# Norm guards and quantization scales on GpSimd, an FFN kept in its rank-32 factors, fewer bias and penalty steps, new engine orders

### Which function is being tuned?

```python
def _layernorm(x, axis=-1, eps=1e-05):
    m = jnp.mean(x, axis=axis, keepdims=True)
    v = jnp.var(x, axis=axis, keepdims=True)
    return (x - m) / jnp.sqrt(v + eps)

def _L0_ffn_ref(x, U1, V1, b1, U2, V2, b2):        # U1 128x32, V1 32x512
    P = jnp.einsum('bsd,dr->bsr', x, U1)
    H = jax.nn.gelu(jnp.einsum('bsr,rf->bsf', P, V1) + b1)
    Q = jnp.einsum('bsf,fr->bsr', H, U2)
    return jnp.einsum('bsr,rd->bsd', Q, V2) + b2

def fp4_quant_dequant(x):                          # blocks of 16, in the last FFN
    xb = x.reshape(shape[:-1] + (shape[-1] // BLOCK, BLOCK))
    scale = jnp.max(jnp.abs(xb), axis=-1, keepdims=True) / 6.0
    scale = jnp.maximum(scale, jnp.float32(1e-12))
    xn = xb / scale
    idx = jnp.searchsorted(_MID, jnp.abs(xn))
    q = _GRID[idx] * jnp.sign(xn) * scale
    return q.reshape(shape)

x = x + _L0_attn_ref(_layernorm(x, axis=-1), ...)      # state-space convolution and gate
x = x + _L0_xattn_ref(_layernorm(x, axis=-1), ctx_1024, ctx_1024, mask_1x1xSxS2_ik0, ...)
x = x + _L0_ffn_ref(_layernorm(x, axis=-1), ...)
x = x + _L1_attn_ref(_layernorm(x, axis=-1), ...)      # self-attention
x = x + _L1_xattn_ref(_layernorm(x, axis=-1), ctx_1024, ...)   # linear attention, ends in a norm
x = x + _L1_ffn_ref(_layernorm(x, axis=-1), ...)       # fp4 gate, up and down
```

### What does the change do?

- `+eps` of all 28 norm stages, and the 15 scales of the block quantization (peak times a sixth, at least 1e-12), go from VectorE to GpSimd, as `tensor_scalar` on the same tiles. The inverse of a scale stays on VectorE and the scaling on GpSimd.
- First FFN: no product U1 V1 (one matmul of 32 x 128 by 512 columns and one copy of 128 x 512 fall away). Each group is multiplied by U1 repeated four times (`ffn_ranks`), copied by ScalarE (`rank_copy`), and the four hidden pieces are matmuls of 32 rows each, at four row positions of the array.
- The bias rows are split in bfloat16 parts in two VectorE steps over 128 partitions instead of five steps on one partition and three small transfers.
- The penalties (128 x 2048 bfloat16) are spread to one room by VectorE and to the three others by one transfer, instead of four VectorE copies.
- All engine orders and the banks are new.

```diff
-    def guard(self, dve, g):
-        dve.eng.wait_ge(*dve.done(self.name, "variance", g))
-        dve.mark(dve.eng.tensor_scalar(self.ve[:, g, :], self.mv[:, g, :, 1], EPS, None, ALU.add),
-                 self.name, "moments", g)
-
-    def rstd(self, pool, g, dve):
-        pool.wait_ge(*dve.done(self.name, "moments", g))
-        pool.tensor_tensor(self.rs[:, g, :], self.ve[:, g, :], self.half[:], ALU.pow).then_inc(self.rstd_ready, 1)
+    def guard(self, pool, g, dve):
+        pool.eng.wait_ge(*dve.done(self.name, "variance", g))
+        pool.mark(pool.eng.tensor_scalar(self.ve[:, g, :], self.mv[:, g, :, 1], EPS, None, ALU.add),
+                  self.name, "guarded", g)
+
+    def rstd(self, pool, g):
+        pool.eng.wait_ge(*pool.done(self.name, "guarded", g))
+        pool.eng.tensor_tensor(self.rs[:, g, :], self.ve[:, g, :], self.half[:], ALU.pow).then_inc(self.rstd_ready, 1)
...
-    def scales(self, dve, i, x):
-        dve.eng.wait_ge(*dve.done(self.name, "peaks", i))
-        dve.mark(dve.eng.tensor_scalar(self.of(self.sc, i, x), self.of(self.am, i, x), SIXTH, 1e-12, ALU.mult, ALU.max),
-                 self.name, "scale", i)
+    def scales(self, pool, i, x, dve):
+        pool.wait_ge(*dve.done(self.name, "peaks", i))
+        pool.tensor_scalar(self.of(self.sc, i, x), self.of(self.am, i, x), SIXTH, 1e-12, ALU.mult,
+                           ALU.max).then_inc(self.scale_made, 1)
...
-            def rank_product():
-                out = banks.take(pe, "uv", 0, (uv_ready, 1))
-                pe.wait_ge(ranks_loaded, 16)
-                pe.matmul(out[:, 0:FC * P], ranks[:, 0:P], ranks[:, P:(1 + FC) * P], start=True,
-                          stop=True).then_inc(uv_made, 1)
...
+            def ffn_ranks(g):
+                by_feature("rank", g, (ranks_ready, g + 1), xT2_ready, w["U1"], xT[:, g])
...
-                if g == 0:
-                    pe.wait_ge(uv_ready, 1)
-                pe.wait_ge(xT2_ready, g + 1)
+                pe.wait_ge(ranks_ready, g + 1)
                 for f, out in enumerate(outs):
-                    pe.matmul(out[:, 0:W], uv[:, f * P:(f + 1) * P], xT[:, g], start=True, stop=True).then_inc(h_made, 1)
+                    at = slice(f * RANK, (f + 1) * RANK)
+                    pe.matmul(out[:, 0:W], w["V1"][at, :], one[at, g], start=True, stop=True,
+                              tile_position=(f * RANK, 0)).then_inc(h_made, 1)
...
-            def pen_room(r):
+            def pen_room():
                 dve.wait_ge(penT_ready, 1)
-                dve.tensor_copy(bias_pen[:, r], penT[:].unsqueeze(1).broadcast_to([P, NH, P])).then_inc(pen_spread, 1)
+                dve.tensor_copy(bias_pen[:, 0], penT[:].unsqueeze(1).broadcast_to([P, NH, P])).then_inc(pen_spread, 1)
...
                 if k == 0:
                     dve.wait_ge(rows_loaded, 16)
-                    dve.memset(ones[:], 1.0)
-                    step = dve.tensor_copy(part[:, 0, :], both)
+                    dve.wait_ge(first_loaded, 16)
+                    own.mark(dve.scalar_tensor_tensor(rest[:], high(both), w["peel"][:, 0:1], both, ALU.mult, ALU.add),
+                             "biases")
                 else:
-                    dve.wait_ge(*own.done("biases", k - 1))
-                    if k % 2 == 0:
-                        step = dve.tensor_copy(part[:, k // 2, :], rest[:])
-                    else:
-                        step = dve.tensor_tensor(rest[:], both if k == 1 else rest[:], part[:, k // 2, :], ALU.subtract)
-                own.mark(step, "biases", k)
+                    dve.wait_ge(*own.done("biases"))
+                    dve.scalar_tensor_tensor(parts[:], high(rest[:]), w["peel"][:, 1:2], rest[:], ALU.mult,
+                                             ALU.add).then_inc(biases_split, 1)
...
-            def uv_copy():
-                act.wait_ge(uv_made, 1)
-                act.copy(uv[:], bank("uv", 0, FC * P)).then_inc(uv_ready, 1)
+            def rank_copy(g):
+                act.wait_ge(*columns.done("rank", g))
+                act.copy(one[:, g], bank("rank", g)).then_inc(ranks_ready, 1)
...
+            def copy_rooms():
+                sp.wait_ge(pen_spread, 1)
+                first = bias_pen[:, 0].rearrange("p h q -> p (h q)")
+                sp.dma_start(bias_pen[:, 1:ROOMS].rearrange("p r h q -> p r (h q)"),
+                             first.unsqueeze(1).broadcast_to([P, ROOMS - 1, NH * P])).then_inc(rooms_copied, 16)
```

More of the change, by code:

```diff
@@ L64 @@
     "tensor": """
[L65 to L79, removed]
@@ new lines @@
+        mixes.0@2 inverse.1@1 finals.0@4 keys.0@3 spectra.2@6 turn0.2@5 mixes.1@7 pen_turn@2 turn0.3@1
+        any_rows@0 gates.2@4 keys.1@3 inverse.2@5 turn1.0@6 finals.1@1 mixes.2@7 queries.0@2 spectra.3@4
+        gates.3@0 finals.2@5 peaks.00@6137 inverse.3@2 peaks.01@4506 turn1.1@1 mixes.3@2 queries.1@3 values.0@7
+        finals.3@1 peaks.10@4253 turn_shifts.0@7 values.1@0 peaks.11@6174 turn1.2@2 queries.2@5 scores.00@3620
+        peaks.20@1745 values.2@3 turn_shifts.1@6 weigh.00@2 scores.01@0167 peaks.21@3425 turn1.3@0 turn_raw.00@1
@@ new lines @@
+        weigh.01@6 scores.10@7304 turn_shifts.2@2 queries.3@6 turn_raw.01@5 values.3@1 peaks.30@7362
+        scores.11@0415 turn_on.00@7 turn_on.01@3 kv_rows.0@6 peaks.31@0732 weigh.10@4 weigh.11@1 turn_raw.10@5
+        project.0@6 turn_raw.11@0 scores.20@7431 turn_shifts.3@2 turn_on.10@6 scores.21@5026 weigh.20@7
+        scores.30@4315 turn_on.11@0 turn2.0@7 weigh.21@2 scores.31@6430 turn_raw.20@7 turn_raw.21@2 project.1@1
+        weigh.30@5 turn_on.20@6 turn_on.21@7 ffn_ranks.0@4 turn_weight.0@2 kv_sums.0@1 project.2@3
@@ new lines @@
+        energies.1@1 feature_rows.1@3 energies.2@7 kv_rows.2@0 kv_rows.3@6 turn3.3@3 turn_e.1@1 kv_sums.1@7
+        turn4.0@0 self_out.1@1 lin_queries.0@3 turn_e.2@0 features.3@1 feature_rows.2@6 energies.3@3
+        self_out.2@1 numerators.0@6 turn4.1@0 feature_rows.3@1 turn_e.3@3 lin_queries.1@0 self_out.3@1
+        lin_out.0@3 kv_sums.2@7 numerators.1@6 turn4.2@0 kv_sums.3@1 lin_queries.2@0 turn_weight.5@7
+        turn_weight.6@1 lin_out.1@3 turn4.3@6 lin_queries.3@0 numerators.2@6 numerators.3@0 lin_out.2@3
@@ new lines @@
+    "scalar": """
+        decays magnitudes cosines apply0.0 taps_copy spectrum_copy xT0.0 apply0.1 xT0.1 gate_gelu.0 conv.0
+        ss_gelu.0 conv.1 gate_gelu.1 apply0.2 key_copy.0 apply0.3 xT0.2 key_own.00 key_own.01 xT0.3 ss_gelu.1
+        apply1.0 gate_gelu.2 conv.2 xT1.0 key_copy.1 ss_gelu.2 key_own.02 key_own.03 key_own.10 key_own.11
+        key_own.12 gate_gelu.3 apply1.1 conv.3 query_own.00 query_own.01 xT1.1 ss_gelu.3 value_copy.0
+        query_own.02 query_own.03 query_own.10 key_own.13 shift_copy.0 apply1.2 xT1.2 value_copy.1 query_own.11
+        query_own.12 exps.000 exps.001 exps.002 exps.003 w_squaring.0 shift_copy.1 value_copy.2 raw_copy.00
+        apply1.3 exps.010 exps.011 exps.012 exps.013 xT1.3 query_own.13 raw_copy.01 exps.100 exps.101
+        shift_copy.2 w_squaring.1 exps.102 exps.103 value_copy.3 exps.110 oT_copy.00 oT_copy.01 exps.111
+        exps.112 exps.113 key_values.0 w_squaring.2 raw_copy.10 raw_copy.11 shift_copy.3 oT_copy.10 exps.200
+        exps.201 exps.202 exps.203 exps.210 exps.211 raw_copy.20 exps.212 exps.213 exps.300 exps.301 oT_copy.11
+        xT2.0 raw_copy.21 exps.302 exps.303 exps.310 exps.311 exps.312 exps.313 raw_copy.30 oT_copy.20
+        oT_copy.21 rank_copy.0 ffn_gelu.00 ffn_gelu.01 ffn_gelu.02 ffn_gelu.03 raw_copy.31 xT2.1 place_weight.0
+        low.0 sums_copy.0 rank_copy.1 xT2.2 oT_copy.30 oT_copy.31 ffn_gelu.10 ffn_gelu.11 ffn_gelu.12
+        rank_copy.2 ffn_gelu.13 apply3.0 ffn_gelu.20 low.1 ffn_gelu.21 ffn_gelu.22 ffn_gelu.23 xT2.3
+        place_weight.1 xT3.0 low.2 rank_copy.3 feature_copy.0 apply3.1 ffn_gelu.30 ffn_gelu.31 ffn_gelu.32
+        ffn_gelu.33 xT3.1 apply3.2 low.3 energy_exp.0 xT3.2 fn.0 eT.0 feature_copy.1 feature_copy.2 key_values.1
+        apply3.3 fn.1 energy_exp.1 energy_exp.2 key_values.2 apply4.0 eT.1 xT3.3 xT4.0 key_values.3 lin_query.0
+        feature_copy.3 fn.2 eT.2 denominators.0 apply4.1 energy_exp.3 xT4.1 fn.3 eT.3 sums_copy.1 lin_query.1
+        denominators.1 apply4.2 xT4.2 sums_copy.2 sums_copy.3 lin_query.2 apply4.3 denominators.2 xT4.3
+        lin_query.3 apply5.0 denominators.3 place_weight.2 place_weight.3 x_squaring.0 apply5.1 place_weight.4
+        place_weight.5 place_weight.6 place_weight.7 place_weight.8 xT5.0 x_squaring.1 silus.00 apply5.2
+        silus.01 xT5.1 x_squaring.2 silus.10 h_squaring.00 apply5.3 silus.11 xT5.2 h_squaring.01 silus.20
+        x_squaring.3 h_squaring.10 xT5.3 h_squaring.11 silus.21 h_squaring.20 silus.30 silus.31 hidden_copy.00
+        hidden_copy.01 h_squaring.21 h_squaring.30 hidden_copy.10 hidden_copy.11 h_squaring.31 hidden_copy.20
+        hidden_copy.21 hidden_copy.30 hidden_copy.31""",
@@ new lines @@
+    "gpsimd": """
```

(58 more changed lines are left out.)

197 lines of the change are left out of this document (79 added, 118 removed).

### What did one profiled run look like?

One profiled execution on the slowest core, in us unless ns is written; L12 is line 12 of the kernel. 1 busy time (PEld: TensorE's weight loads), 2 busy tenths in 40 slices (PEclk: granted clock), 3 DMA queues, 4 the chain that ended last, 5 costly groups with the idle time before them and its releaser, 6 DMA issues.

```text
span 165.6 us, 3213 instructions; the slowest of 8 cores (165.2 to 165.6 us)
## 1 busy us (share of the span) xinstructions
PE 138.9 (84%) x1016; PEld 91.2 (55%) x1016; DVE 127.0 (77%) x431; ACT 112.4 (68%) x295; POOL 62.5 (38%) x101
## 2 busy tenths in 40 slices
PE   0087997999999999999999999988867288849973
PEld 0076763574734544555588688876645144426862
DVE  1629999999989677507284755468999999999991
ACT  3454889577784754685888799999757385636441
POOL 6115667501160000003833611134262546757920
PEclk9999999999999999999999999999999957995999
DMA  4998000000000000000000000000000000000003
GB/s 86 274 257 291 11 2 4 4 0 1 4 4 3 1 4 4 6 4 0 4 0 0 4 2 0 0 4 2 0 0 0 0 0 4 2 0 0 2 0 127
DMA packets 3024, 4.60 MB, mean 28 GB/s; under 512 B 1024, under 2 KB 2208, under 8 KB 3008
## 3 DMA queue, kind: packets, MB, share of 16 engines
q1 hardware_dynamic: 3008, 4.40, 9.4%
HBM read 3.80 MB, written 0.52 MB: 26 GB/s over the span
## 4 chain that ended last, share of the span: by engine, by line
PE 62%; DVE 21%; ACT 6%; POOL 4%; issue 4%; DMA 2%; POOLq 1%; DVEq 0%; ACTq 0%
PE bank L803 5%; PE bank L626 5%; PE bank L641 5%; PE bank L622 5%; PE bank L686 4%; PE bank L602 4%; PE bank L494 4%; PE bank L598 4%; DVE wide L1065 3%; PE bank L477 3%; DVE n_st L246 2%; POOL k_own L330 2%; PE bank L486 2%; PE bank L748 2%; DVE bias_pen L326 2%
## 5 line engine op out<-in xcount | busy, mean ns | idle before, releaser
L262 POOL TENSOR_TENSOR n_rs<-n_ve,neg_half 128x2 f32<-128x2 f32 x28 | 20.2, 726 | 72.0 <-DVE n_ve L257 68.2
L1271 ACT ACTIVATE probs<-bank 120x512 f32<-120x512 f32 x32 | 17.5, 607 | 10.9 <-PE bank L626 10.9
L990 DVE TENSOR_REDUCE nm<-bank 128x4 f32<-128x480 f32 x32 | 19.3, 647 | 2.6 <-PE bank L602 2.6
L272 ACT ACTIVATE xn<-x,n_nb,n_rs 128x128 f32<-128x128 f32 x40 | 17.7, 498 | 3.0 <-DVE n_nb L266 2.8
L803 PE MATMUL bank<-guT,xT 128*128 128x352 f32 x32 | 14.3, 600 | 1.9 <-ACT xT L1196 1.9
L1196 ACT COPY xT<-bank 128x256 f32<-128x256 f32 x24 | 8.9, 376 | 8.4 <-PE bank L477 8.3
L246 DVE BATCH_NORM_STATS2 n_st<-x 128x6 f32<-128x128 f32 x48 | 11.4, 279 | 0.3
L803 PEld LDWEIGHTS bank<-guT,xT 128*128 128x128 f32 x32 | 7.5, 250 | 6.4 <-issue 3.0
L626 PE MATMUL bank<-q_own,kT 32*128 32x512 f32 x64 | 9.1, 640 | 0.0
L1426 POOL TENSOR_TENSOR x<-x,all_rows 128x256 f32<-128x256 f32 x12 | 8.9, 757 | 0.2 <-DVE xn L279 0.2
L641 PEld LDWEIGHTS bank<-probs,vbd 120*32 120x32 f32 x256 | 6.5, 109 | 4.1 <-issue 2.5
(11 more groups left out here) (214 smaller groups left out, 388.5 us busy)
## 6 DMA issues: line engine op xcount, KB each, us to landing
all_late<-in_all_late SPq DMA_DIRECT2D x1, 755.0 KB, 9.8
all_rows<-in_all_rows SPq DMA_DIRECT2D x1, 576.0 KB, 7.3
all_early<-in_all_early SPq DMA_DIRECT2D x1, 515.5 KB, 6.2
x<-in_x SPq DMA_DIRECT2D x4, 128.0 KB, 5.1
ctx<-in_ctxT SPq DMA_DIRECT2D x1, 512.0 KB, 9.1
out<-x SPq DMA_DIRECT2D x4, 128.0 KB, 2.1
all_first<-in_all_first SPq DMA_DIRECT2D x1, 256.5 KB, 3.1
gu_high<-in_gu_high SPq DMA_DIRECT2D x1, 256.0 KB, 8.8
```

The costliest lines, as they stand in the source:

```text
L262: pool.tensor_tensor(self.rs[:, g, :], self.ve[:, g, :], self.half[:], ALU.pow).then_inc(self.rstd_ready, 1)
L272: last = act.activation(out[:, b, :], x[:, b, :], ACT.Identity, bias=self.nb[:, g, b:b + 1], scale=self.rs[:, g, b:b + 1])
L990: dve.tensor_reduce(nm[:, g, b, HPG * i:HPG * (i + 1)], banks.of["peak", u][:, 0:HPG * LC].rearrange("p (h k) -> p h k", h=HPG), AX.X, ALU ...
L1271: act.activation(probs[:, j % 2, 4 * i:4 * i + 4, :].rearrange("p h q -> p (h q)"), banks.of["score", u][0:LC, :], ACT.Exp, scale=float(HD ...
```

### What were the times without the change?

| what | value |
|---|---|
| median of 3 runs | 167.61 us |
| profiled execution, its own time | 167.4 us |
| its span, slowest core (all cores 165.2 to 165.6) | 165.6 us |
| PE busy (TensorE matmul) | 138.9 us, 84% |
| DVE busy (VectorE) | 127.0 us, 77% |
| ACT busy (ScalarE) | 112.4 us, 68% |
| POOL busy (GpSimd) | 62.5 us, 38% |
| chain that ended last | PE 62%, DVE 21%, ACT 6%, POOL 4%, issue 4% |

### What happened to the run time?

Change in run time: +1.5%.

The changed kernel took 170.11 us (median of 4 runs, 169.71 to 170.46), the kernel before 167.55 us beside it (167.44 to 167.72). The ratio is 1.0151, 95% interval 1.0128 to 1.0175: slower by 2.6 us. The profiled execution took 170.33 us with spans of 166.7 to 167.5 us by core, against 165.2 to 165.6 us before. So 1.9 us of the 2.6 lie inside the span of the slowest core.

What follows compares the result with a forecast made beforehand. It took TensorE, with VectorE or ScalarE close beside it, as the bound, and VectorE in the linear attention. Gains of 1.2 + 0.85 + 0.8 + 1.4, about 4.2 us off, gave 163.4 us, range 160.6 to 166.8.

Steps and rivals of the forecast that it cites:

- the hidden matmuls as a saving of 0.8 us: First FFN: each hidden matmul group 0.75 us less on TensorE, 3.0 in all, only 0.8 counted as ScalarE is nearly full.
- The early work of VectorE: Before 42 us: about half of VectorE's saved work falls here, where TensorE stood idle for 2.8 us; 1.2 us gain.
- VectorE's loss of 13 us: Whole kernel: VectorE loses about 13 us of work through guards, penalty copies, block scales and the bias split.
- Linear attention and last FFN: Last stretches: some 5 us of VectorE work go, but the end was already a GpSimd chain; 1.4 us gain.
- The rank product U1 V1 that falls away: Stretch where TensorE is full: TensorE no longer makes this product, an estimated 0.85 us gain.
- The way named for the other side: Last third: scales and guards wait behind GpSimd operations, TensorE runs more at low clock; 169.0 us; slower 0.11.

### Why was the prediction wrong?

The forecast was 163.4 us with a range of 160.6 to 166.8 and 85% for faster; the kernel took 170.1 us, 2.6 us more than the 167.55 beside it.

**The main cause is the first FFN in its two rank-32 factors: in the orders of before they alone cost 3.6 us.** A ladder of kernels, each against the kernel before, shows it:

| kernel | ratio to before | step |
|---|---|---|
| before's orders, only bias split and penalty transfer new | 1.0009 (0.9984 to 1.0033) | +0.2 us |
| and the FFN in two factors | 1.0223 (1.0160 to 1.0286) | +3.6 us |
| and the new orders | 1.0259 (1.0225 to 1.0292) | +0.6 us |
| and the scales on GpSimd | 1.0249 (1.0229 to 1.0269) | -0.2 us |
| and the guards on GpSimd: the change | 1.0151 (1.0128 to 1.0175) | -1.6 us |

A step is the difference of two ratios times 167.6 us. Only the second and the last are larger than the intervals: two factors cost 3.6 us (by the intervals 2.5 to 4.7), of which about 0.9 is the placing of a transpose in that kernel, an estimate; guards on GpSimd give 1.6 us back. Part of that 1.6 may be owed to the place of the guards in the kernel compared with, where all 28 stood directly behind their aggregations (15 of 28 did before).

The stretch from the last scores to the last self-attention output holds the first FFN, and took nearly the same on all eight cores of each kernel:

| kernel | us, by core |
|---|---|
| before, and with only bias split and penalty transfer new | 34.2 to 34.3 |
| and the FFN in two factors | 37.8 to 37.9 |
| and the new orders | 35.7 to 35.8 |
| the change | 36.3 |

So the change lost 2.1 us here, 0.8 us in the last 50 us, and had won 1.2 us up to the last scores (by core from 80.4 to 81.0 us down to 79.1 to 79.8). Of the 2.1 us, 0.5 came with the guards on GpSimd. The other 1.5 us hold the factors and the new orders together, and how they divide stays open: the new orders won 2.1 us in this stretch against the orders of before with factors, though they also moved work of later layers into it, and a kernel with the new orders and the product U1 V1 was not run. What the new orders won here they lost again in the last stretch: with guards and scales on VectorE it took 50.5 to 51.5 us on seven cores (52.8 on one) in the orders of before and 53.1 to 53.7 us in the new ones, part of which may again be the place of the guards. The prediction had no term for them; over the whole kernel they came to +0.6 us, within the intervals.

**The step that failed: the hidden matmuls as a saving of 0.8 us.** For each group of sequences the four 128-row products with U1 V1 became one product with U1, a copy by ScalarE and four 32-row products. The prediction put a group at 0.75 us less on TensorE, 3.0 in all, and counted 0.8 of it because ScalarE was nearly full. That a group gets cheaper for TensorE was right: eight matmul pieces took 0.71 us instead of 1.89. From start to next start a group of hidden products fell from 1.73 us to 0.64, and the rank product took 0.53, so the saving was 0.56 us rather than 0.75. The Trainium skill, "TensorE: Matmul & The Clock Gate", section "Measured speedup vs the span model", has 3.07 times for four row tiles with 512 columns; by this trace it is 1.89 / 0.71 = 2.7 times with 256 columns. But the sign was wrong. The hidden products no longer come straight from the transposed norm. They wait for a rank product and for ScalarE's copy of it, and ScalarE is the engine that has the gelus to do. In the orders of before TensorE was idle for 3.7 of 18 us from 84 us on and ScalarE for 4.3, against 0.15 and 1.8 with the product. In the changed kernel, whose orders put other stages between, TensorE is idle for 1.8 us from 85 to 110 us (0.3 before) while ScalarE is busy for 23.6 of 25 us, and for the copy of the third group TensorE waited 0.55 us, because that copy stood behind three gelus. So a saving on TensorE was bought with four copies and four hand-overs through a ScalarE that already had 23.2 of these 25 us to do. The Trainium skill again, "TensorEngine Tiling (Array Packing)", section "PSUM Bottleneck", warns that after packed matmuls the copy out of PSUM may be the bottleneck, and this trace agrees: 1.57 us of gelus stand behind 0.71 us of matmuls. The prediction had the row that says so (ScalarE busy 11.36 of 13 and 11.88 of 12 us) and used it only to shrink a gain; it should have charged some 1.2 us for the four copies (0.27 to 0.39 us each up to the next start), and the waits.

**The early work of VectorE (less bias and penalty work before 42 us), 1.2 us counted, brought nothing measurable.** With the bias split and the penalty transfer alone TensorE's last projection ended at 87.38 us instead of 88.51, so the gain of 1.1 us was there. On VectorE, nearly full from 114 us on, 0.8 of it was gone again: the first centring started at 119.94 us instead of 120.31 (one key-feature step was recorded at 0.97 us instead of 0.41; why, is open). The time was the same within 0.3%. It was right that the load on VectorE fell, but not where the end is decided.

**VectorE's loss of 13 us was mis-sized.** Its recorded busy time fell by 7.2 us. The bias and penalty steps, put at over 4.3 us, took it from 127.0 to 125.2 us. The 43 guards and scales were put at 8.3 us, the sum of their lengths. What they are worth hangs on the order. In the orders of before, moving them all to GpSimd took VectorE's busy time from 124.8 to 121.8 us (core 0 of both kernels, FFN in factors), 3.0 us; in the new orders, putting them back took it from 119.8 to 128.4 us, 8.6 us. One reason can be read off: a guard directly behind the aggregation that it reads costs about 0.19 us, one that stands elsewhere 0.06 to 0.08 us (rows in the last section).

**Linear attention and last FFN (some 5 us less work for VectorE), 1.4 us counted, gave a small loss.** From the last self-attention output to the end of the span it took 50.6 us before and 51.4 after. The chain went over to GpSimd from 140 to 157 us (scales of 0.3 to 0.46 us between scalings and unscalings of 0.7 to 1.1 us), and giving the scales back to VectorE gained only 0.4 us, as the chain then ran through VectorE's queue.

**The rank product U1 V1 that falls away, 0.85 us counted,** is part of the FFN's step and wasn't measured alone.

**The way named for the other side** (scales and guards queue up on GpSimd, low clock, 169.0 us) came near in time and was not the mechanism: the guards there were a gain over the whole kernel, the scales were within the intervals (0.4 us dearer there with the guards, 0.2 us cheaper without them), and the clock doesn't tell the kernels apart. The granted clock (1.00 is 2.4 GHz, 0.50 is 1.2 GHz, values between are stretches of both) was 0.74 to 0.76 by core from 131 to 144 us before and is 0.74 to 1.00 now; from 110 to 131 us it was 0.99 to 1.00, with TensorE busy for 14.05 of the 21 us on one core, and is 0.85 to 1.00, with 16.17 us. A core that has 1.00 and 0.74 in both kernels is still 1.4 us longer (165.5 and 166.9 us).

What stays open: the time outside the span (time less the slowest core's span) was 1.8 us before and 2.2 to 2.8 us in the four executions of the change, some 0.7 us of the measured 2.6, that no trace row shows. It was 1.8 us too with only the bias and penalty steps new, and 2.0 to 3.0 us once the FFN was in factors.

### What carries over to other kernels?

Before cutting matmul time by splitting a product into factors, ask which engine reads the intermediate, and whether that engine has time: a stage that halves TensorE's work but adds a copy and a hand-over to the engine that already paces the stretch can make it longer; here it cost 3.6 us. Price a stage in series (product, copy, product, consumer), not by the sum of one engine. And price a small VectorE instruction by what the distances between starts would be without it, in the place where it stands: directly behind the instruction whose result it reads a guard cost more than twice as much as elsewhere. Put the stretches of two kernels side by side as well as their times: an order that wins 2 us in one stretch and loses 2 in another looks like nothing in the total.

### What did the runs show of the hardware?

Rows of VectorE's timeline, in the kernel with only the bias and penalty steps new: a small instruction that doesn't need the result of the one ahead starts well before that one has ended.

```profile
121.78 0.24 DVE L256 BATCH_NORM_AGGREGATE n_mv<-n_st 128x2 f32<-128x6 f32 x2
121.93 0.45 DVE L250 BATCH_NORM_STATS2 n_st<-x 128x6 f32<-128x128 f32 x2
...
122.30 0.15 DVE L261 TENSOR_SCALAR n_ve<-n_mv 128x2 f32<-128x2 f32 x1
122.36 1.74 DVE L1068 RECIPROCAL wide<-wide 128x256 f32<-128x256 f32 x1
...
127.27 0.14 DVE L307 TENSOR_SCALAR qx_sc<-qx_am 128x16 f32<-128x16 f32 x1
127.32 0.24 DVE L256 BATCH_NORM_AGGREGATE n_mv<-n_st 128x2 f32<-128x6 f32 x2
```

The guard at 122.30 is recorded for 0.15 us and the reciprocal starts 0.06 us behind it; the scale at 127.27 holds the next one up by 0.05 us. It is otherwise with a guard directly behind the aggregations that it reads, here in the changed kernel with its guards back on VectorE:

```profile
118.16 0.23 DVE L257 BATCH_NORM_AGGREGATE n_mv<-n_st 128x2 f32<-128x6 f32 x2
118.42 0.17 DVE L262 TENSOR_SCALAR n_ve<-n_mv 128x2 f32<-128x2 f32 x1
118.50 0.24 DVE L257 BATCH_NORM_AGGREGATE n_mv<-n_st 128x2 f32<-128x6 f32 x2
```

The guard starts 0.26 us behind the start of its two aggregations, after they have ended, where the statistics at 121.93 started 0.15 us behind the start of theirs, and it holds up the next by 0.08 us: 0.19 us for such a guard, an estimate from these rows (0.26 less 0.15, and 0.08). On GpSimd nothing of this kind is seen: in the changed kernel's chain a scale of 0.46 us (148.71) and the pauses of 0.08 to 0.09 us around it stand in full length in the queue.
